# A decoder layer on eight cores: two of the four top-8 rounds on the larger halves of split rows, no fillers in the middle, a new order

### Which function is being tuned?

```python
x = _layernorm(x + attn(x, ...))          # RMS norm, causal conv of 4, silu, decayed scan, gate, projection
x = _layernorm(x + xattn(x, ctx, ctx))    # 16 heads of 8 channels
x = _layernorm(x + ffn(x))                # 128 -> 512 -> 128, inputs and weights rounded to 8 bits

# in xattn, L = 128
scores = einsum('bhqe,bhke->bhqk', Q, K) / sqrt(8)
top_vals, top_idx = top_k(scores, 32)
scores = full(-inf).at[..., top_idx].set(top_vals)
context = einsum('bhqk,bhke->bhqe', softmax(scores), V)
```

### What was edited?

Units 1 to 30 first write, for two units at once, the larger of each pair (column c, column c + 64) into the left half of `split` and the smaller into the right half. Rounds 0 and 1 then look only at the left 64 columns, rounds 2 and 3 at all 128. The `idle` and `pad` steps go, and so does the zero write ahead of `weigh`. GpSimd operations with one arithmetic step and none behind it get a second one that changes nothing (`mult` then `add` of 0, `min` then `max`), and the quantiser's steps are paired otherwise. `ORDER` is another list, in which rounds of neighbouring units take turns.

```diff
+HALF, BATCH = S // 2, 2
 WARM = (8, 1, 2, 2, 3, 6, 7, 5, 3, 2, 3, 18, 3, 9,)
 TAIL_FROM = 10
-IDLE = (9, 12, 5, 2, 6, 1, 3, 4, 1, 3, 3, 2, 5,)
-PAD = (9, 4, 2, 2, 2, 6,)
...
@@ ORDER, the stretch of units 24 to 26 in both @@
-    top.99 hidden.0 top.100 exps.22 scores.28 h_round.0 weigh.23 falls.24 top.101 rank.23 clip_hidden.0 times_v.20
-    scores_copy.28 top.102 barred.23 scores.29 exps.23 bar_rest.23 turn_gaps.24 top.103 top.104 signs.24 idle.9
+    clip_hidden.0 scores_copy.29 top.99 exps.22 top.104 barred.23 weigh.23 relu.0 gaps.24 top.102 bar_rest.23
+    times_v.20 turn_gaps.24 times_v.21 top.103 signs.24 attn_residual.1 top.108 ffn_out.0 gaps.25 exps.23 rank.24
...
@@ ORDER, its end in both @@
-    times_v.30 h_round.1 probs_turn.31 probs_turn.32 exps.31 clip_hidden.1 exps.32 warm.10 times_v.31 times_v.32
-    hidden_bias.2 warm.11 xq_turn.2 attn_sum.2 attn_rstd.2 relu.1 x2.2 clip_x2.2 ffn_out.1 xqT_copy.2 out_sum.1
-    warm.12 hidden.2 ffn_residual.2 out_mean.1 clip_hidden.2 out_spread.1 out_rstd.1 out_offset.1 warm.13 ffn_out.2
-    out.1 out_sum.2 out_rstd.2 out.2
+    on_turn.2 oT_copy.2 exps.30 attn_out.2 x2.1 probs_turn.31 probs_turn.32 times_v.30 clip_x2.1 exps.31 exps.32
+    times_v.31 x2_round.1 times_v.32 hidden_bias.1 xq_turn.1 attn_sum.2 xqT_copy.1 attn_rstd.2 hidden.1 h_round.1
+    x2.2 clip_x2.2 clip_hidden.1 xq_turn.2 hidden_bias.2 xqT_copy.2 relu.1 hidden.2 ffn_residual.1 clip_hidden.2
+    ffn_out.1 warm.10 out_sum.1 ffn_residual.2 out_mean.1 ffn_out.2 out_spread.1 warm.11 out_sum.2 out_rstd.1
+    out_rstd.2 out_offset.1 out.1 out.2 warm.12 warm.13
...
-        SLOTS, RESTS, RING, MARKS = 8, 2, 4, 2
+        SLOTS, PAIRED, RING, MARKS = 8, 4, 4, 2
...
-        sc_sb, rest = sb("sc_sb", [P, SLOTS, HG, S]), sb("rest", [P, RESTS, HG, S])
+        sc_sb, rest = sb("sc_sb", [P, SLOTS, HG, S]), sb("rest", [P, HG, S])
+        split = sb("split", [P, PAIRED, HG, S])
...
+        def split_in_two(u):
+
+            return 0 < u < UNITS - 1
+
+        def batch(u):
+
+            return range(u, min(BATCH * (u // BATCH + 1), UNITS - 1))
...
-                self.e.tensor_scalar(out_[:, c], in_[:, c], EXP_CEIL, None, ALU.min).then_inc(m[g].sem(ready), 1)
+                self.e.tensor_scalar(out_[:, c], in_[:, c], EXP_CEIL, 0.0, ALU.min, ALU.max).then_inc(m[g].sem(ready), 1)
...
-                self.e.tensor_scalar(cc[:, c], cum[:, c], 20.0, None, ALU.min).then_inc(m[g].sem("cc_ready"), 1)
+                self.e.tensor_scalar(cc[:, c], cum[:, c], 20.0, 0.0, ALU.min, ALU.max).then_inc(m[g].sem("cc_ready"), 1)
...
-                    st.done(g_.tensor_scalar(convdiag[:, j, :], ident, convw[:, j:j + 1], None, ALU.mult))
+                    st.done(g_.tensor_scalar(convdiag[:, j, :], ident, convw[:, j:j + 1], 0.0, ALU.mult, ALU.add))
...
-                    g_.tensor_scalar(hu[part_], hr[part_], MAGIC + 127.0, None, ALU.min)\
+                    g_.tensor_scalar(hu[part_], hr[part_], MAGIC + 127.0, MAGIC - 128.0, ALU.min, ALU.max)\
...
                 u, r = divmod(n, ROUNDS)
                 s = u % SLOTS
                 if r == 0 and u > 0:
-                    v.wait_ge(q["scores_copied"], u)
+                    if split_in_two(u):
+                        v.wait_ge(q["highs_made"], u // BATCH + 1)
+                    else:
+                        v.wait_ge(q["scores_copied"], u)
+                if r == ROUNDS // 2 and split_in_two(u):
+                    v.wait_ge(q["lows_made"], u // BATCH + 1)
 
                 def left(j):
-                    return rest[:, u % RESTS, j, :] if r > 0 else sc_sb[:, s, j, :]
+                    if split_in_two(u):
+                        return split[:, u % PAIRED, j, 0:HALF if r < ROUNDS // 2 else S]
+                    return rest[:, j, :] if r > 0 else sc_sb[:, s, j, :]
+
+                def after(j):
+                    return left(j) if split_in_two(u) else rest[:, j, :]
 
                 for j in range(HG):
                     if n == 0:
@@ -860,12 +880,27 @@
                         v.wait_ge(q["last_top_ready"], j + 1)
                     else:
                         st.wait(found[j])
-                    ins = v.match_replace(rest[:, u % RESTS, j, :], top[:, s, j, 8 * r:8 * r + 8], left(j), TAKEN)
+                    ins = v.match_replace(after(j), top[:, s, j, 8 * r:8 * r + 8], left(j), TAKEN)
                     if r == ROUNDS - 1 and j == HG - 1:
                         ins.then_inc(q["topk_done"], 1)
                     else:
                         replaced[j] = st.done(ins)
 
+
+            def halves(u, op, at, made):
+
+                which = batch(u)
+                v.wait_ge(q["scores_copied"], which[-1])
+                wait(v, q["topk_done"], which[-1] - PAIRED + 1)
+                s, p, n = u % SLOTS, u % PAIRED, len(which)
+                v.tensor_tensor(split[:, p:p + n, :, at], sc_sb[:, s:s + n, :, 0:HALF], sc_sb[:, s:s + n, :, HALF:S],
+                                op).then_inc(q[made], 1)
+
+            def highs(u):
+                halves(u, ALU.max, slice(0, HALF), "highs_made")
+
+            def lows(u):
+                halves(u, ALU.min, slice(HALF, S), "lows_made")
...
-            def keep_going(n):
-
-                for _ in range(IDLE[n]):
-                    mm(ps_ctx[:, HG * S:].rearrange("p (j s) -> p j s", j=HG), half[:, :],
-                       half[:, :].unsqueeze(1).broadcast_to([P, HG, S]))
-
-            def add_zeros(n):
-
-                for _ in range(PAD[n]):
-                    mm(ps_probsT[:, 0:HG * S].rearrange("p (j s) -> p j s", j=HG), zeros[:, :],
-                       half[:, :].unsqueeze(1).broadcast_to([P, HG, S]), start=False, stop=False)
...
                 wait(t, q["probsT_copied"], u)
-                mm(ps_probsT[:, 0:HG * S].rearrange("p (j s) -> p j s", j=HG), zeros[:, :],
-                   half[:, :].unsqueeze(1).broadcast_to([P, HG, S]), stop=False)
                 for j in range(HG):
-                    mm(ps_probsT[:, token(j)], fall[:, u % MARKS, j, :], ident, start=False, stop=False)
+                    mm(ps_probsT[:, token(j)], fall[:, u % MARKS, j, :], ident, start=(j == 0), stop=False)
```

More of the change, by code:

```diff
@@ L115 @@
[L115 to L154, removed]
@@ L160 @@
[L160 to L164, removed]
@@ L175 @@
-    bar_rest.27 top.118 gaps.29 rank.28 exps.27 attn_spread.1 times_v.26 top.119 barred.28 weigh.28 top.120
-    attn_rstd.1 bar_rest.28 times_v.27 out.0 falls.29 top.121 turn_gaps.29 exps.28 signs.29 attn_offset.1 idle.10
-    weigh.29 top.122 rank.29 x2.1 times_v.28 barred.29 top.123 clip_x2.1 top.124 neg_max.30 x2_round.1 idle.11
-    bar_rest.29 exps.29 neg_max.31 gaps.30 sum_of_top.30 top.125 idle.12 times_v.29 falls.30 xq_turn.1 turn_gaps.30
-    ctx_copy.3 top.126 hidden_bias.1 inverse.3 on_turn.2 signs.30 normalise.3 top.127 last_exps.31 rank.30 weigh.30
@@ L180 @@
[L180 to L184 removed]
+    warm.0 setup_marks.0 setup_idents.0 squares.0 setup.0 rms.0 xs.0 xs_turn.0 x_turn.0 ctx_turn.0 xn.0 ctxT_copy.0
@@ new lines @@
+    conv.0 setup_keys.0 project_kv.0 warm.1 warm.2 warm.3 conv_exp.0 warm.4 conv_cap.0 warm.5 conv_sigmoid.0
+    k_copy_low.0 silu.0 project_dt.0 xT_copy.0 project_values.0 dt_exp.0 project_gate.0 wqc.0 dt_cap.0 rope.0 bias.0
+    softplus.0 wqc_copy.0 cum.0 rope_sum.0 kw.0 bias_copy.0 cap_cum.0 gate_exp.0 vin.0 squares.1 decay.0 warm.6
+    kw_copy.0 gate_cap.0 chunk_cum.0 setup_mix.0 decays.0 chunk_decay.0 warm.7 state.0 chunk_exps.0 rms.1 warm.8
+    seed.0 ctx_turn.1 squares.2 carry_cum.0 mk.0 xs.1 carry.0 gate_sigmoid.0 xs_turn.1 mix.0 warm.9 xn.1
@@ new lines @@
+    mixer_residual.0 gated.0 mk_copy.0 clip_xn.1 rms.2 project_out.0 conv.1 k_copy_high.0 mixer_sum.0 mixer_rstd.0
+    raw_start.0 first_raw.0 conv_exp.1 mixer_offset.0 project_v.0 xs.2 x1.0 first_scores.0 ctxT_copy.1 x1_turn.0
+    top.0 xs_turn.2 x1T_copy.0 xn.2 falls.0 project_q.0 top.1 conv_cap.1 q_copy.0 clip_xn.2 scores.1 top.2 conv.2
+    scores_copy.1 top.3 conv_sigmoid.1 highs.1 scores.2 lows.1 top.4 conv_exp.2 silu.1 gaps.0 top.5 project_dt.1
+    project_values.1 scores_copy.2 conv_cap.2 dt_exp.1 top.6 scores.3 v_copy.1 dt_cap.1 residual.0 scores_copy.3
@@ new lines @@
+    top.7 falls.1 softplus.1 highs.2 scores.4 conv_sigmoid.2 lows.2 project_kv.1 cum.1 turn_gaps.0 scores_copy.4
+    weigh.0 top.8 k_copy_low.1 cap_cum.1 scores.5 decay.1 top.9 silu.2 scores_copy.5 top.12 decays.1 scores.6 rope.1
+    signs.0 chunk_cum.1 highs.4 rank.0 top.10 k_copy_high.1 project_gate.1 project_dt.2 vin.1 scores_copy.6 top.16
+    chunk_decay.1 scores.7 dt_exp.2 state.1 gaps.1 v_attn_copy.0 v_attn_copy.1 top.13 chunk_exps.1 barred.0 seed.1
+    gate_exp.1 top.11 scores_copy.7 bar_rest.0 ctx_turn.2 turn_gaps.1 carry_cum.1 top.14 exps.0 carry.1 signs.1
@@ new lines @@
+    rank.1 top.15 gate_cap.1 dt_cap.2 mixer_residual.1 gate_sigmoid.1 lows.4 mix.1 gaps.2 top.20 weigh.1 barred.1
```

(88 more changed lines are left out.)

27 lines of the change are left out of this document (4 added, 23 removed).

### What does the profiler show before the change?

The page is one execution under the profiler, slowest core; times in us unless marked ns, Lnnn a source line. Parts: engine busy times, 40 slices in busy tenths (PEclk is TensorE's granted clock), DMA queues, the critical chain, the costliest instruction groups (busy, mean ns, idle before and its releaser), DMA issues.

```text
span 135.6 us, 3339 instructions; the slowest of 8 cores (134.0 to 135.6 us)
## 1 busy us (share of the span) xinstructions
PE 119.6 (88%) x847; PEld 93.2 (69%) x847; DVE 117.2 (86%) x696; ACT 110.3 (81%) x361; POOL 87.9 (65%) x180
## 2 busy tenths in 40 slices
PE   5799989989867999999689998899999888898990
PEld 3577667768654967887477876777768767767770
DVE  5439498998999999999999999999999999993342
ACT  4268988998779689888998489979898999998651
POOL 7987357897799397997896348723848584450410
PEclk9999999999999999999998699999999999999998
DMA  3892000000000000000000000000000000010001
GB/s 70 166 265 85 2 5 5 0 0 0 0 2 5 0 0 0 2 0 7 0 0 0 5 2 2 2 0 0 5 2 0 0 5 0 2 39 2 5 0 39
DMA packets 3069, 2.46 MB, mean 18 GB/s; under 512 B 229, under 2 KB 2794, under 8 KB 3050
## 3 DMA queue, kind: packets, MB, share of 16 engines
...
...
## 4 chain that ended last, share of the span: by engine, by line
PE 40%; ACT 24%; POOL 15%; DVE 9%; issue 9%; ACTq 0%; POOLq 0%
PE ps_probsT L1464 12%; PE ps_rank L1464 6%; PE ps_scores L1464 6%; PE ps_ctx L1464 5%; DVE top L843 4%; DVE rest L863 3%; ACT qT L1047 3%; PE ps_rank L1702 3%; ACT barredT L1313 3%; PE ps_e L1464 3%; PE ps_d L1464 3%; ACT prT L1330 2%; POOL fall L784 2%; ACT signT L1304 2%; POOL convdiag L656 2%
## 5 line engine op out<-in xcount | busy, mean ns | idle before, releaser
L843 DVE MAX8 top<-rest 128x8 f32<-128x128 f32 x192 | 45.9, 282 | 0.0
L863 DVE MATCH_REPLACE8 rest<-top,rest 128x128 f32<-128x128 f32 x130 | 35.0, 278 | 0.0
L784 POOL TENSOR_TENSOR fall<-sc_sb,top 128x256 f32<-128x256 f32 x31 | 19.5, 631 | 8.6 <-PE ps_probsT L1464 7.2
L774 POOL TENSOR_TENSOR gap<-sc_sb,top 128x256 f32<-128x256 f32 x31 | 19.1, 616 | 5.2 <-DVE top L843 2.7
L1464 PE MATMUL ps_scores<-kmaskT,qT 128*128 128x256 f32 x62 | 20.1, 407 | 0.1
L1464 PE MATMUL ps_probsT<-ident_sb,fall 128*128 128x128 f32 x124 | 19.5, 281 | 0.0
L1313 ACT ACTIVATE barredT<-ps_rank,cst 128x256 bf16<-128x256 f32 x31 | 14.7, 474 | 3.9 <-PE ps_rank L1464 3.0
L1464 PEld LDWEIGHTS ps_probsT<-ident_sb,fall 128*128 128x128 f32 x124 | 16.9, 198 | 0.9 <-issue 0.5
L863 DVE MATCH_REPLACE8 rest<-top,sc_sb 128x128 f32<-128x128 f32 x64 | 17.2, 277 | 0.0
L1464 PEld LDWEIGHTS ps_ctx<-vaug,prT 128*128 128x128 f32 x120 | 15.4, 191 | 0.6 <-ACT prT L1330 0.2
L843 DVE MAX8 top<-sc_sb 128x8 f32<-128x128 f32 x64 | 15.1, 278 | 0.7 <-ACT sc_sb L1047 0.7
...
## 6 DMA issues: line engine op xcount, KB each, us to landing
...
out<-out_sb SPq DMA_DIRECT2D x1, 128.0 KB, 1.9
out<-out_sb SPq DMA_DIRECT2D x2, 64.0 KB, 1.6
```

The lines of the kernel that those rows point to most:

```text
L774: g_.tensor_tensor(gap[:, u % MARKS, :, :], sc_sb[:, s, :, :], top[:, s, :, TOPK - 1:TOPK].broadcast_to([P, HG, S]), ALU.subtract)\
L784: g_.tensor_tensor(fall[:, u % MARKS, :, :], sc_sb[:, s, :, :], top[:, s, :, 0:1].broadcast_to([P, HG, S]), ALU.subtract)\
L843: ins = v.max(top[:, s, j, 8 * r:8 * r + 8], left(j))
L863: ins = v.match_replace(rest[:, u % RESTS, j, :], top[:, s, j, 8 * r:8 * r + 8], left(j), TAKEN)
```

### What were the times without the change?

| | us |
|---|---|
| time, median of 3 runs | 137.2 (136.22 to 137.2) |
| span of the profiled execution, slowest core | 135.6 (cores: 134.0 to 135.6) |
| busy PE, DVE, ACT, POOL | 119.6, 117.2, 110.3, 87.9 |
| DVE `max`, 256 of 128x128 | 45.9 + 15.1 |
| DVE `match_replace`, 194 of 128x128 | 35.0 + 17.2 |
| POOL `convdiag`, four, on the chain of waits | 2.4 |
| PE `ps_probsT<-half,zeros`, 56 | 12.4 |

### What did the forecast say?

VectorE was taken to bound the kernel where the change acts. From 137.2 us: 6 off for the split, 2 back for waits, 1 off at the start, 0.5 at the tail, giving 131.7; predicted 131.5, range 128 to 136.5.

### Faster or slower?

New time over old: 1.019, so slower.

The changed kernel takes 139.8 us (139.62 to 143.42), the kernel before 137.2; the ratio is 1.019, 95% interval 1.016 to 1.023. The experiments further down were measured beside other executions of the kernel before, seven each time, with medians of 136.5 to 137.3 us. In all comparisons here disturbed executions are left out of the ratios; where too few were left for a ratio, the whole spread is given.

A forecast was written before the change was run, and what follows sets the result against it.

The forecast's parts named there:

- the start: Kernel's start: GpSimd's operations such as `convdiag` get shorter and lose some 2 us, of which 1 us counted on the path.
- the top-8 stretch: Middle of the kernel, VectorE's rounds: 6 us saved over 30 units, with 2 us taken back for waits.
- the end: Kernel's tail: 18 fillers dropped from ahead of the last matmuls, 0.5 us saved.
- The rival: TensorE without fillers falls to 1.2 GHz repeatedly and becomes the bound: about 141 us; slower by over 1% got 0.11.
- the lost fillers as room: Middle: ScalarE must do 8.8 us of work in about 9.4; TensorE losing its fillers makes room.
- the price of the half-making operations: VectorE, middle: two tensor_tensor of 256 columns per two units, about 0.33 us each, so 0.33 us per unit.
- The split: VectorE, units' rounds: net saving of 0.2 us per unit, 6 us over 30 units, if other engines keep up.
- The saved part: VectorE, rounds 0 and 1: four `max` and four `match_replace`, each 64 columns shorter, save 0.55 us per unit.
- The 2 us taken back for waits: Middle: 2 us added back for waits at ScalarE and in the reordered list.

### Why was the prediction wrong?

It said 131.5 us (its sum came to 131.7), within 128 to 136.5, and faster; the kernel takes 139.8.

**Main cause of the slower kernel: TensorE's clock.** The change takes every filler matmul out of the middle. In the changed kernel the granted clock falls from 2.4 to 1.2 GHz at 34 us on half of the cores and at 66 and 111 us on all; behind the first fall VectorE waits up to 1.8 us at a time for scores. Three measurements speak for it:

- With the fillers alone left out of the kernel before, it takes 143.0 us instead of 136.5, and its cores have a clock of 0.915 to 0.947 instead of 0.984 to 1.000.
- In the profiled execution of the changed kernel, cores with a mean clock of 0.975 take 135.3 to 135.6 us, those with 0.950 136.0 to 136.4, and the one with 0.938 138.0. In that execution this last core alone sets the time; in another of the same length cores at 0.950 with 137.9 us do.
- Over seven executions of the kernel before, cores with a clock of 1.00 need 134.0 us in the median, with 0.99 134.4 and with 0.98 135.5.

The account: a core of the changed kernel without a fall in the top-8 stretch would need 18.9 + 101.5 + 11.6 + 2.8 = 134.8 us, which is an estimate from its stage means and from a core that had no fall there when 49 fillers were put into the changed kernel's gaps (101.45 us from the first top-8 operation to the last). Another core of that variant, with a clock of 1.000, took 134.5 us. The mean core of the kernel before needs 134.7. Its slowest has 135.6, 0.9 more; the slowest of the changed kernel has 138.0, 3.2 more. The difference, 2.3 us, is nearly all of the 2.6 that the times show.

**The clock explains why the kernel is slower, not why it fails to be 5.5 us faster.** By the same account the changed kernel would only be even with the kernel before if its clock held. The forecast missed by 8.1 us. Stage by stage, the start is 2.1 us worse than forecast (1.1 longer instead of 1 shorter), the top-8 stretch without the fall 1.3 worse (2.7 shorter instead of 4), the end 2.0 worse (1.5 longer instead of 0.5 shorter), and the clock makes 2.3. This division is an estimate from the means of one execution of each kernel; in the changed kernel the cores that start their first round later have the shorter stretch, so the stages are not independent.

**The rival.** The forecast named the clock as its strongest way to a slower kernel and gave it 0.11 with 141 us. That the clock would fall was right, the chance far too small, and TensorE did not become the bound in its place: VectorE still has only 3.3 us of waits in the 104.75 us of the slowest core's stretch. The forecast counted the lost fillers as room, though the trace before showed a fall to 0.83 even with them. The Trainium skill, TensorE: Matmul & The Clock Gate, "What's actually happening", has the gate open by activity, with two levels. The trace agrees on the levels: where the fillers went into the gaps, a core read 0.50 from 121.4 to 138.5 us. The falls of the slowest core follow stretches with TensorE's waits; but another core had the same waits at 32 to 34 us (1.19 us the longest, against 1.18) and kept its clock, so what decides between them stays open.

**The step that failed in the sum: the price of the half-making operations.** The split gains 1 us, not 6. The saved part was priced well: `max` fell from 0.197 to 0.130 us and `match_replace` from 0.193 to 0.126, for 120 of each 120 x 0.134 = 16.1 us, forecast 16.5. But the half-making operations cost 28 x 0.469 + 4 x 0.23 = 14.1 us, forecast 10, so 2.0 us are left of 6.5. A 256-column one takes the forecast 0.32 us where it is undisturbed, and up to 0.76 beside a GpSimd operation. With GpSimd's two subtractions cut to 16 columns of each head it takes 0.35 to 0.38, and at a clock of 0.975 the top-8 stretch falls from 101.7 to 99.6 and 100.0 us. The Trainium skill, SBUF — State Buffer, "Who interferes with whom", says that a VectorE instruction with two SBUF inputs contends with a GpSimd instruction that reads SBUF. This trace agrees, with 0.32 and 0.61 us. With the split undone the changed kernel takes 140.7 us, ratio to before 1.021 against 1.019: the two intervals overlap, and the stretch is 0.8 us longer on average and 1.2 at a clock of 0.975.

**The start did not gain 1 us, it lost 1.1.** GpSimd's operations did get short: `convdiag` 600 to 395 ns, a 256-column cap 844 to 400. But the first top-8 step starts at 18.9 us instead of 17.8. With the old list's start in the changed kernel it starts at 17.4, so the order delays it, not the operations. At a clock of 0.975 the cores are then 1.2 us faster, but the slowest core had 0.914 to 0.938 and the median time did not fall (140.8 us, 138.9 to 141.2 in five executions). The operations alone in the old list weren't tried.

**The end did not gain 0.5 us; its two stages lost 1.1 and 0.4.** The forecast moved 18 tail fillers away from the last matmuls; in fact 30 of the 33 stand behind the last real matmul. But the first steps of the FFN of the sequence before the last have moved behind the last top-8 step, which is the likely reason for the loss and was not measured by itself. With the old end under the new middle the clock falls inside it, and it takes 15.2 us up to the last output write instead of 11.6, 142.75 us in all.

**The 2 us taken back for waits** did not come where the forecast put them, at ScalarE's load. Cores at 0.975 wait 0.6 us in the top-8 stretch, less than the 1.3 of the kernel before; the slowest core waits 3.3 us, almost all of it for scores that came late behind TensorE's half clock.

What stays open: no execution has the new list and a clean clock on all cores. All fillers put back, each behind the step it followed in the old list, gave 146.6 us. 49 of them in the gaps seen took away the falls at 34, 66 and 111 us, but others came from 91 us on, 143.5 us in the median.
